# A table of last-edge positions: rows of 64 bytes in place of 4

## What was changed

Each row of `pos_tab` has LINE = 16 integers in place of one, and only the first is used. The scatter writes whole rows from a tile `number`, whose other 15 columns are zeroed once at the start of the stage; VectorE fills the targets and the numbers with two copies in place of one. The fill of the table (3.2 MB in place of 0.2) is issued from ScalarE's queue at the start of setup, after a memset on VectorE, where before SyncE issued it behind the weight loads. Combine loads whole rows and gathers by their first column. The diff, cut (`ag_` buffers change as `pj_` ones do):

```diff
-POS_ROWS = 125
+LINE = 16
-def scatter_positions(nc, K, pos, tiles, semaphore):
+def scatter_positions(nc, K, pos, number, tiles, semaphore):
...
-            in_=pos[:, T + n:T + n + 1], in_offset=None, bounds_check=N - 1, oob_is_err=False,
+            in_=number[:, n, :], in_offset=None, bounds_check=N - 1, oob_is_err=False,
...
-        no_edge = t.sb("no_edge", [POS_ROWS, N // POS_ROWS], I32)
+        no_edge = t.sb("no_edge", [P, N * LINE // P], I32)
...
-                sp.wait_ge(fills_set, 2)
-                sp.dma_start(K.pos_tab.rearrange("(p a) c -> p (a c)", p=POS_ROWS), no_edge[:]).then_inc(fills_out, 16)
+                sp.wait_ge(fills_set, 1)
...
-                nc.gpsimd.memset(no_edge[:], E).then_inc(fills_set, 1)
...
             def _(dve):
+                nc.vector.memset(no_edge[:], E).then_inc(no_edge_set, 1)
                 dve.wait_ge(index_in, 16 * len(index_loads))
...
             def _(act):
+                act.wait_ge(no_edge_set, 1)
+                act.dma_start(K.pos_tab.rearrange("n c -> (n c)").rearrange("(p a) -> p a", p=P), no_edge[:]).then_inc(fills_out, 16)
...
-        pos = [t.sb(f"pj_pos{s}", [P, 2 * T], I32) for s in range(4)]
+        pos = [t.sb(f"pj_pos{s}", [P, T], I32) for s in range(4)]
+        number = [t.sb(f"pj_number{s}", [P, T, LINE], I32) for s in range(4)]
...
-                        nc.vector.tensor_copy(pos[st.slot(4)][:], K.cols_at(K.pos_cols, st.j)).then_inc(pos_done, 1)
+                        nc.vector.tensor_copy(pos[st.slot(4)][:], K.cols_at(K.pos_cols, st.j, 0, T))
+                        nc.vector.tensor_copy(number[st.slot(4)][:, :, 0], K.cols_at(K.pos_cols, st.j, T, 2 * T)
+                                              ).then_inc(pos_done, 1)
...
+                for s in range(4):
+                    nc.vector.memset(number[s][:], 0).then_inc(number_clear, 1)
+                dve.wait_ge(number_clear, 4)
...
-        last_edge = [t.sb(f"cb_last_edge{s}", [P, T], I32) for s in range(4)]
+        last_edge = [t.sb(f"cb_last_edge{s}", [P, T, LINE], I32) for s in range(4)]
...
-                            in_offset=bass.IndirectOffsetOnAxis(ap=last_edge[st.slot(8) // 2][:, col:col + 1], axis=0),
+                            in_offset=bass.IndirectOffsetOnAxis(ap=last_edge[st.slot(8) // 2][:, col, 0:1], axis=0),
...
-        self.pos_tab = dram("pos_tab", (N, 1), I32)
+        self.pos_tab = dram("pos_tab", (N, LINE), I32)
```

More of the change, by code:

```diff
@@ L55 @@
 WR = 3 * H + 1
-POS_ROWS = 125
+LINE = 16
 EARLY = 3
 NOWHERE = 1 << 20
-assert N % POS_ROWS == 0
+assert N * LINE % P == 0
 assert N == E and C == P and NU <= P and DUP % T == 0
@@ L280, in setup @@
         vec, dst_ready, rows_ready, parts = t.sems("setup_vec", "dst_ready", "rows_ready", "bias_parts")
+        no_edge_set = t.sem("no_edge_set")
         skip_nat, skip_done, edge_zero = t.sems("skip_turned", "skip_done", "edge_zero")
@@ L520, in project @@
         pr = [t.sb(f"pj_pr{s}", [P, 3 * T * C]) for s in range(2)]
-        pos = [t.sb(f"pj_pos{s}", [P, 2 * T], I32) for s in range(4)]
+        pos = [t.sb(f"pj_pos{s}", [P, T], I32) for s in range(4)]
+        number = [t.sb(f"pj_number{s}", [P, T, LINE], I32) for s in range(4)]
+        number_clear = t.sem("pj_number_clear")
         psT = [t.psum(f"pj_psT{c}", [P, U]) for c in range(DC)]
@@ L625, in body @@
                             st.back(1).wait_dma(pool, pos_out, EARLY)
-                        scatter_positions(nc, K, pos[st.slot(4)], range(EARLY), pos_out[st.slot(4)])
+                        scatter_positions(nc, K, pos[st.slot(4)], number[st.slot(4)], range(EARLY), pos_out[st.slot(4)])
                 sweep(pool, NU, 2, 1, body, cycle=4, apart=K.pool_waits)
@@ L1224, in aggregate @@
         rows = [t.sb(f"ag_rows{s}", [P, T, C]) for s in range(4)]
-        pos = [t.sb(f"ag_pos{s}", [P, 2 * T], I32) for s in range(4)]
+        pos = [t.sb(f"ag_pos{s}", [P, T], I32) for s in range(4)]
+        number = [t.sb(f"ag_number{s}", [P, T, LINE], I32) for s in range(4)]
+        number_clear = t.sem("ag_number_clear")
         psV = [t.psum(f"ag_psV{s}", [P, U]) for s in range(2)]
@@ L1346, in body @@
                         st.back(1).wait_dma(pool, pos_out, T - EARLY)
-                    scatter_positions(nc, K, pos[st.slot(4)], range(EARLY, T), pos_out[st.slot(4)])
+                    scatter_positions(nc, K, pos[st.slot(4)], number[st.slot(4)], range(EARLY, T), pos_out[st.slot(4)])
                 sweep(pool, NU, 2, 0, body, cycle=4, apart=K.pool_waits)
@@ L1409, in load @@
                         sp.dma_start(last_edge[slot // 2][:], unit_rows(K.pos_tab, unit_of(st)).rearrange(
-                            "(p t) c -> p (t c)", t=T)).then_inc(edge_in[slot // 2], 16)
+                            "(p t) c -> p t c", t=T)).then_inc(edge_in[slot // 2], 16)
                 def body(st):
@@ L1767, in stat_half, with cols_at @@
         return self.stat[:, bass.ds(half_unit(st), 1), half].rearrange("p a b -> p (a b)")
-    def cols_at(self, cols, j):
+    def cols_at(self, cols, j, lo=0, hi=None):
         if isinstance(j, int):
-            return cols[:, j, :]
-        return cols[:, bass.ds(j, 1), :].rearrange("p a b -> p (a b)")
+            return cols[:, j, lo:hi]
+        return cols[:, bass.ds(j, 1), lo:hi].rearrange("p a b -> p (a b)")
 STAGES = [setup, project, attend, softmax, readout, aggregate, combine]
```

## What the kernel has to compute

```python
xn = layernorm(x)
m = xn @ W_n2m.T;  q, k, v = heads(m @ Wq.T + bq), heads(m @ Wk.T + bk), heads(m @ Wv.T + bv)
e = heads((edge_attr @ W_edge.T) @ We.T)
alpha = softmax_by_dst(einsum(q[dst], k[src] + e) * scale)
out = segment_sum((v[src] + e) * alpha, dst)          # zero for a node without edges
beta = sigmoid([out, x_r, out - x_r] @ Wbeta.T)       # x_r = m @ Wskip.T + bskip
x = x + (beta * x_r + (1 - beta) * out) @ W_m2n.T + linear_attention(xn)
return x + layernorm(x) @ weight.T + bias
```

## Baseline

| | us |
|---|---|
| median of 3 runs | 3520.52 (3513.07 to 3539.66) |
| profiled execution | 3528.27, span 3526.2 |

### One profiled run, no edit

How to read it: one execution, slowest core, us unless ns; L and a number is a source line. 1 busy time by engine, 2 the same in 40 slices (tenths; PEclk the granted TensorE clock), 3 DMA queues, 4 the chain that set the end, 5 groups by cost and what they waited for, 6 DMA issues and landing times. The chain is left out here.

```text
span 3526.2 us, 82573 instructions
## 1 busy us (share of the span) xinstructions
PE 3073.0 (87%) x20325; PEld 2769.6 (79%) x20349; DVE 2958.1 (84%) x8073; ACT 1931.1 (55%) x4227; POOL 2379.5 (67%) x2687
## 2 busy tenths in 40 slices
PE   3777788799999999999335659999999999999999
PEld 2555566688888888888324449999999999999998
DVE  4666677688888888888676769999999999999998
ACT  2555566433233332333124557777777777777776
POOL 3766677677777777777123337777777777777775
PEclk9999999999999999999668989999999999999999
DMA  3999999766566666665149973333333333443442
GB/s 107 198 193 193 197 231 224 218 199 192 187 191 190 195 188 192 191 194 180 47 104 176 196 182 98 111 107 111 113 107 108 114 109 107 111 111 109 109 112 75
DMA packets 317927, 535.66 MB, mean 152 GB/s; under 512 B 72725, under 2 KB 141869, under 8 KB 317681
## 3 DMA queue, kind: packets, MB, share of 16 engines
q1 hardware_dynamic: 261428, 432.03, 45.8%
q0 software_dynamic: 56448, 103.06, 12.0%
HBM read 326.85 MB, written 208.03 MB: 152 GB/s over the span
## 5 line engine op out<-in xcount | busy, mean ns | idle before, releaser
L791 POOL DMA_INDIRECT at_kv<-kv_tab,at_idx x392 | 399.9, 1020 | 120.2 <-issue 119.2
L1437 POOL DMA_INDIRECT cb_ax<-run_tab,cb_last_edge x392 | 385.4, 983 | 132.4 <-issue 109.9
L797 POOL DMA_INDIRECT at_qd<-q_tab,at_idx x392 | 372.9, 951 | 119.5 <-issue 114.6
L998 ACT ACTIVATE at_ex<-at_z,minus_one 128x512 f32<-128x512 f32 x196 | 141.8, 724 | 428.4 <-DVE at_z L838 428.4
L960 PE MATMUL at_acc<-at_xn,at_phi 128*128 128x257 f32 x1568 | 371.7, 380 | 0.0
L225 POOL DMA_INDIRECT pos_tab<-pj_pos x294 | 300.0, 1021 | 80.6 <-issue 70.5
L179 PE MATMUL at_psK<-mixks_high,at_xnT_low 128*128 128x384 f32 x784 | 296.3, 378 | 41.3 <-DVE at_z L838 41.1
L592 DVE TENSOR_TENSOR pj_pr<-pj_psP,b_kvqs 128x512 f32<-128x512 f32 (+1 forms) x392 | 190.9, 549 | 149.8 <-DMA q_tab<-pj_pr 148.7
L960 PEld LDWEIGHTS at_acc<-at_xn,at_phi 128*128 128x128 f32 x1568 | 288.0, 189 | 32.4
L671 ACT ACTIVATE pj_xn<-pj_x,pj_mr 128x256 f32<-128x256 f32 x392 | 214.2, 595 | 135.4 <-DVE pj_mr L600 135.2
L180 PE MATMUL at_psK<-mixks_low,at_xnT_high 128*128 128x384 f32 x784 | 264.2, 337 | 0.0
(11 more groups left out here) (275 smaller groups left out, 11258.8 us busy)
## 6 DMA issues: line engine op xcount, KB each, us to landing
pj_x<-in_x_dram SPq DMA_DIRECT2D x98, 512.0 KB, 9.1
kv_tab<-pj_pr SPq DMA_DIRECT2D x98, 512.0 KB
at_x<-in_x_dram SPq DMA_DIRECT2D x98, 512.0 KB, 4.1
cb_x<-in_x_dram SPq DMA_DIRECT2D x196, 256.0 KB, 2.9
out_dram<-cb_y SPq DMA_DIRECT2D x196, 256.0 KB
q_tab<-pj_pr SPq DMA_DIRECT2D x98, 256.0 KB
vj_tab<-at_vj SPq DMA_DIRECT2D x98, 256.0 KB, 2.2
skip_tab<-at_skip SPq DMA_DIRECT2D x98, 256.0 KB
```

The costliest lines, as they stand in the source:

```text
L791: nc.gpsimd.indirect_dma_start(out=kv[st.slot(6)][:, n, :], out_offset=None, in_=K.kv_tab[:, :], in_offset=bass.IndirectOffsetOnAxis(ap=id ...
L797: nc.gpsimd.indirect_dma_start(out=qd[st.slot(6)][:, n, :], out_offset=None, in_=K.q_tab[:, :], in_offset=bass.IndirectOffsetOnAxis(ap=idx ...
L1437: nc.gpsimd.indirect_dma_start(out=ax[st.slot(8)][:, n, 0, :], out_offset=None, in_=K.run_tab[:, :], in_offset=bass.IndirectOffsetOnAxis(a ...
```

## Expected

It took scattered 4-byte writes holding up plain DMA packets to bound project and aggregate, with GpSimd and VectorE the next limits: 3520 - 55 (project) - 40 (aggregate) + 5 (setup) = 3430 us, 8 in 10 between 3385 and 3525.

## On the chip

| | before | after |
|---|---|---|
| median of 10 runs, us | 3534.17 (3513.07 to 3542.05) | 3439.32 (3434.28 to 3442.95) |
| span of the profiled execution, us | 3526.2 | 3437.9 |

A forecast was written before the change was run, and what follows sets the result against it.

The forecast's parts named there:

- The DMA engines are full because of the scatters: Project and aggregate: small scattered writes hold up plain packets; shares 1.02 and 0.98, scatter queue busy only 2.6% in project.
- Writes that share a stretch of HBM, not short writes: Project and aggregate: 4-byte writes fall on shared HBM lines; rows of 64 bytes give each node its own line.
- GpSimd is the next limit in project, at 5.5 us a unit: Project: without the hold-up GpSimd paces units at 5.5 us, not 6.2; ceiling about 70 us, 55 counted.
- Aggregate gains 40 us: Aggregate: VectorE's 2.0 us a unit becomes 2.3 with another copy and waits, 225 us in all, a gain of 40.
- The second copy: Aggregate: another small VectorE copy per unit, priced at 0.17 us; in project VectorE was said to have room.
- Setup loses 5 us: Setup: the 3.2 MB fill takes an estimated 11 us, mostly beside idle DMA engines, adding 5 us at the end.
- Combine stays as it is: Combine: the 32 KB index load is off the path, as TensorE is busy 1415 of 1441 us; no change counted.

## Looking back

### Why the prediction was right in its sum and wrong in two steps

The forecast was 3430 us, 3385 to 3525, and the kernel took 3439.32 where the kernel before took 3534.17, 2.6% less by the ratio of 0.974. The main cause is that in the kernel before 4-byte scattered writes landed packed closely together in HBM and held up the plain loads and stores that shared the DMA engines with them; a row of 64 bytes for each node ends that. Project fell from 627.1 to 559.1 us, and it takes the same 559.1 us when the kernel before issues all its scatters and drops every row. Aggregate fell by 66.6 us, and combine gave 38.2 back, because VectorE's loop there came to lie at another place of its instruction stream.

- **The DMA engines are full because of the scatters: right.** With all scattered rows dropped and every scatter still issued, project took 559.1 us and a DMA share of 0.68 in place of 627.1 us and 1.02. That the scatter queue itself was busy only 2.6% didn't speak against it: the cost stood in the packets of the plain queue, which took 99.3% of the engines' time for 45.04 MB before and 66.2% for 54.36 MB after.
- **Writes that share a stretch of HBM, not short writes: right, and 64 bytes a node were more than was needed.** With 4-byte writes 64 bytes apart the kernel took 3441.9 us, as with whole rows. Rows of 32 bytes left the share at 0.66, rows of 16 raised it to 0.77; so the clash seems to be within 32 bytes, as far as one run of each shows. What happens in the memory at such a clash no run shows. The specifications in the Trainium skill, "DMA: Bandwidth & Descriptors", put 512 bytes as the least transfer for line rate and say that a shorter one is a read-modify-write. Both lengths here are shorter, and beside them the share was 0.69 with 4-byte and 0.68 with 64-byte writes on lines of their own, as with none landing (0.68); so in this kernel the length alone cost nothing that shows.
- **GpSimd is the next limit in project, at 5.5 us a unit: right.** The timeline after has, at 300 us, 5.53 us from one power to the next and no pause of GpSimd beyond 0.31 us. The prediction kept 55 us of a ceiling of 70; 68.0 came, so this term was 13 us too small.
- **Aggregate gains 40 us: mis-sized.** 2.3 us a unit with waits was assumed; measured were 207.0 us for 98 units, 2.1 us, with VectorE busy 193.6 of 203 us. Without the hold-up the stage runs at the pace of its busiest engine with hardly a wait, and gained 66.6. The second copy was priced at 0.17 us; it takes 0.16, but starts about 0.08 us after the first and runs beside its neighbours, and VectorE's busy time did not grow: 195.25 us in 264 before, 193.60 in 203 after.
- **Setup loses 5 us: 7.3.** The size was nearly right, the overlap was not. The fill of 3.2 MB was issued at 7.5 us, while the index loads were still under way, and VectorE's first use of the indices moved from 19.8 to 27.4 us; so the fill did hold them back, by 7.6 us, where the forecast had it mostly beside idle DMA engines.
- **Combine stays as it is: wrong, by 38.2 us.** It was judged by its data alone, the larger index load off the path. In the trace VectorE stops once in each of 22 rounds of its loop, 2.7 us a time, 59.0 us in all, and waits for no tile; the instruction queue carries 109 packets more (0.91 MB). The two copies, the memsets and the loop counters that the change adds to VectorE's program stand ahead of that loop and moved it by 41 instructions. With 64 idle instructions put ahead of it the kernel took 3406.1 us, 35.8 less than a kernel with the stall measured beside it, and the packets were 32 again. With 41 idle instructions and nothing else of the change the kernel before became 0.8% slower and got the same 141 packets and the same 59 us. Both directions are shown, so the place of the loop in the instruction stream is the cause.

The mechanism was right, but that the sum came so close was luck: two misses cancelled, 13 + 26.6 us more than expected in project and aggregate and 38.2 us lost in combine. Beside the same runs of the kernel before, the new table without the stall has a ratio of 0.958, and with the stall and 4-byte writes 0.967; the 0.974 is from another occasion, on which the kernel before was faster.

Why does a loop that fetches nothing in one place fetch in every round in another? The Trainium skill, "Runtime: NRT & Kernel Launch", section "Instruction fetch mechanics", says that most engines hold two blocks of 16 KiB of instructions, loaded in order, and that a taken branch to a block which is no longer held waits for a DMA.

### What to carry to other kernels

Look for small scattered writes wherever a stage has full DMA engines and a poor rate, even if the queue that issues them is hardly busy. Compare GB/s per DMA share between stages, and give each target a stretch of its own; here 32 bytes were enough, and with a stride of 64 the write could stay at 4 bytes. After any edit of an engine's program, look at the instruction queue's packets and at waits on "issue" that come once in each round of a later loop. A change can move a loop that it doesn't touch; a few idle instructions ahead of it, placed where the engine waits anyway, can show this, and here they mended it.

### What the hardware showed that was not expected

- A write of 4 bytes is harmless alone and dear in company: scattered 64 bytes apart the rows leave the DMA share of project at 0.69 and the rate at 237 GB/s; the same rows, sorted and packed at 4 bytes a node, lift the share to 1.02 while the rate falls to 196 GB/s.
- The kernel before took 3534.17, 3554.55 and, in a single run, 3508.67 us on three occasions, 1.3% apart, and its ten runs of the first occasion spread from 3513.07 to 3542.05; the ten runs of the kernel with 64-byte rows spread only from 3434.28 to 3442.95. So the hold-up seems to vary more than the rest does; why stays open.
- Moving VectorE's loop by 41 instructions costs 37.5 to 38.2 us in combine, about 1.7 us a round, without any change of what it computes.
